# Means from rounded parts in two feed-forward stages, and gate edges exchanged plane by plane

## The diff under test

Rounded totals: ScalarE copies a total to the rounded 32-bit type (`SQR[:, 1]`), VectorE subtracts the copy from the total and rounds the rest (`SQR[:, 2]`), and TensorE sums both parts against a rounded column of 1/512 in two matmuls in place of one in full float32. This is done for all means and variances of the first feed-forward stage, and in the shared stage for all but the first mean. In the feed-forward stage the "back" variance goes from f = 6 to f = 7 and its scaling from 7 to 8, the "ahead" variance from 12 to 13 and its scaling from 13 to 14, and the matmuls of a mean come behind `down`.

Plane-wise edges: the edges of each plane are stored and loaded for themselves, with their own semaphores, two loads per plane in place of twelve for both. The halo matmul of plane 0 comes ahead of plane 1's row tiles and the second image convolution. The image gate's sigmoid is done in halves.

```diff
+    def round_total(act, done, n, e):
+        act.wait_ge(done, n + 1)
+        nc.scalar.activation(SQR[:, 1, :], SQ[:, 0, :], ACT.Copy).then_inc(total_hi, 1)
+
+    def rest_of_total(dve, e):
+        dve.wait_ge(total_hi, e + 1)
+        nc.vector.tensor_tensor(SQR[:, 2, :], SQ[:, 0, :], SQR[:, 1, :].bitcast(F32), ALU.subtract).then_inc(total_lo, 1)
+
+    def mean_of_parts(pe, e):
+        pe.wait_ge(total_lo, e + 1)
+        nc.tensor.matmul(banks[0][:, 0:TC], view(mean_c, 0, [0, P]), SQR[:, 1, :], start=True, stop=False)
+        return nc.tensor.matmul(banks[0][:, 0:TC], view(mean_c, 0, [0, P]), SQR[:, 2, :], start=False, stop=True)
...
+            def exchange(plane):
+
+                for kind in range(2):
+                    sync.wait_ge(pooled[kind][plane], q + 1)
+                for side, rows in ((0, slice(P - PAD, P)), (1, slice(0, PAD))):
+                    at = (side * 2 + plane) * 2 * PAD * EW + EPAD
+                    sync.dma_start(bass.AP(edges_d.tensor, at, [[EW, PAD], [PAD * EW, 2], [1, PN]]),
+                                   pool[rows, :, plane, :]).then_inc(edges_stored[plane], 16)
+                sync.wait_ge(edges_stored[plane], q * 32 + 32)
+                for side, slot in ((0, -QB), (1, QB)):
+                    r = halo_row(side, 0, 0, 0)
+                    src = (side * 2 + plane) * 2 * PAD * EW + EPAD + slot - PAD * SLOTS * QB
+                    sync.dma_start(halo[r:r + 2 * PAD * KS, plane, :],
+                                   bass.AP(edges_d.tensor, src, [[EW, 2 * PAD], [SLOTS * QB, KS], [1, PN]])
+                                   ).then_inc(halo_loaded[plane], 16)
...
@@ gate_tensor, quarter
             plane_tiles(q, 0, 1)
+            plane_tiles(q, 0, 0)
             turn_max(q, 1)
             turn_back(pe, q, 2)
             if not last:
                 turn_piece(pe, q + 1, 0)
-            plane_tiles(q, 0, 0)
             ln_mean(pe, n + 2)
             turn_taps(q, 1)
+            plane_tiles(q, 1, 0)
+            plane_halo(q, 0)
+            image_conv(q, 1)
             plane_tiles(q, 1, 1)
-            image_conv(q, 1)
...
             else:
-                plane_tiles(q, 1, 0)
                 turn_back(pe, q, 3)
-                turn_taps(q, 2)
                 pe.wait_ge(hw_relu, n + 2)
                 ln_var(pe, n + 2)
-                plane_halo(q, 0)
                 plane_halo(q, 1)
+                turn_taps(q, 2)
...
@@ gate_scalar, quarter
             image_relu(q, 0)
+            image_gate(q, 0)
             if not last:
                 keep_turned(act, q + 1, 0)
             keep_weights(act, q, 2)
             ln_square(act, n + 2)
             spread_inverse(act, q, 3)
+            plane_act(q, 0)
...
             else:
                 spread_inverse(act, q + 1, 0)
+                image_relu(q, 1)
+                image_gate(q, 1)
                 spread_scale(act, q, 3)
-                image_relu(q, 1)
                 spread_scale(act, q + 1, 0)
-                image_gate(q)
                 keep_weights(act, q, 3)
-                plane_act(q, 0)
                 plane_act(q, 1)
...
@@ gate_vector, quarter
             keep_mean(q, 1)
+            pool_columns(q, 0)
             quant_scaled(dve, nc.vector, q, 2)
             channel_max(q, 1)
-            pool_columns(q, 0)
-            row_maxima(q)
-            keep_max(q, 1)
+            row_maxima(q, lambda: keep_max(q, 1))
...
@@ ffn_tensor, chunk
+                if back and f == 3:
+
+                    pe.wait_ge(std_ready, n_c(c - 1))
+                    mean_of_parts(pe, c * 4 - 2).then_inc(mean_ready, 1)
+                if back and f == 7:
+                    mean_of_parts(pe, c * 4 - 1).then_inc(var_ready, 1)
+                if ahead and f == 9:
+                    pe.wait_ge(std_ready, nb(c + 1))
+                    mean_of_parts(pe, c * 4).then_inc(mean_ready, 1)
+                if ahead and f == 13:
+                    mean_of_parts(pe, c * 4 + 1).then_inc(var_ready, 1)
...
@@ shared_tensor, chunk
             if ahead:
-                ln_mean(pe, c + (ND0 + 1))
+                if first:
+                    ln_mean(pe, c + (ND0 + 1))
+                else:
+                    pe.wait_ge(normed, c + (ND0 + 2))
+                    mean_of_parts(pe, c * 2 + (SE - 1)).then_inc(mean_ready, 1)
...
@@ shared_dve, chunk
             hidden(c, 0)
+            if ahead:
+                rest_of_total(dve, c * 2 + SE)
             hidden(c, 1)
...
             if ahead:
                 split_lo(dve, c + 1)
                 route(c)
+                if not isinstance(c, int) or c + 2 < NCH:
+                    rest_of_total(dve, c * 2 + (SE + 1))
```

More of the change, by code:

```diff
@@ L100, in metaformer_kernel @@
     mean_w = small("mean_w", [P, P], F32)
+    mean_c = small("mean_c", [P, 1], F32R)
     ident_b = small("ident_b", [P, P], BF16)
@@ L131, in metaformer_kernel @@
     SQ = at("SQ", o + 6272, [P, CT, TC], F32)
+    SQR = at("SQR", o + 6272, [P, CT, TC], F32R)
     sraw = at("sraw", o, [P, NSW // 2, SF], F32)
@@ L332, in ln_var_wide @@
         nc.tensor.matmul(banks[0][:, 0:TC], mean_w[:], SQ[:, 0, :], start=True, stop=True).then_inc(var_ready, 1)
+    total_hi, total_lo, mean_rounded = sem("total_hi"), sem("total_lo"), sem("mean_rounded")
+    def round_total(act, done, n, e):
[8 more added lines that the diff above has]
+        return nc.tensor.matmul(banks[0][:, 0:TC], view(mean_c, 0, [0, P]), SQR[:, 2, :], start=False, stop=True)
     def ln_std_wide(act, n, e):
@@ L669, in n_c @@
         return c * 2 + (NCH + 2) if not isinstance(c, int) or c < NCH - 1 else 3 * NCH - 1
-    x_loaded, edges_stored, halo_loaded = sem("x_loaded"), sem("edges_stored"), sem("halo_loaded")
+    x_loaded = sem("x_loaded")
+    edges_stored, halo_loaded = [[sem(f"{s}{plane}") for plane in range(2)] for s in ("edges_stored", "halo_loaded")]
     pooled = [[sem("column_sums"), sem("row_sums")], [sem("column_maxima"), sem("row_maxima")]]
@@ L726, in quarter @@
             taps(0)
[L728 to L741, removed]
+            exchange(0)
+            exchange(1)
             taps(1)
@@ L755, in gate_sync @@
         sync.wait_ge(wc_stored, 16 * NQ + 16)
-    N_HALO = 16 * 4 * PAD
+    N_HALO = 16 * 2
     def quarters(eng, run):
@@ L822, in plane_tiles @@
             n = CT * QB
[L823 to L827, removed]
+            if kinds and plane == 0 and kind == 1:
+                pe.wait_ge(mean_kept, q + 1)
+            if kinds and plane == 1 and kind == 0:
+                pe.wait_ge(stat_ready, q * 2 + 2)
             if kinds:
@@ L834, in plane_tiles @@
                 nc.tensor.matmul(banks[2 - plane][:, lo * n:hi * n], band[:, kind * KS + t, PAD:PAD + P], src,
-                                 start=t == PAD and kind == 1, stop=False)
+                                 start=t == PAD and kind != plane, stop=False)
         def plane_halo(q, plane):
-            pe.wait_ge(halo_loaded, q * N_HALO + N_HALO)
+            pe.wait_ge(halo_loaded[plane], q * N_HALO + N_HALO)
             pe.wait_ge(halo_w_loaded, N_HALO_W)
@@ L868, in quarter @@
                 turn_piece(pe, q + 1, 0)
-            plane_tiles(q, 0, 0)
             ln_mean(pe, n + 2)
             turn_taps(q, 1)
+            plane_tiles(q, 1, 0)
+            plane_halo(q, 0)
+            image_conv(q, 1)
             plane_tiles(q, 1, 1)
-            image_conv(q, 1)
             if last:
-                plane_tiles(q, 1, 0, range(0, 2))
+                turn_back(pe, q, 3)
                 pe.wait_ge(hw_relu, n + 2)
                 ln_var(pe, nb(0))
-                plane_tiles(q, 1, 0, range(2, 4))
+                plane_halo(q, 1)
                 ln_spread(pe, nb(0))
-                plane_tiles(q, 1, 0, range(4, KS))
-                turn_back(pe, q, 3)
                 turn_taps(q, 2)
-                plane_halo(q, 0)
-                plane_halo(q, 1)
                 turn_taps(q, 3)
             else:
-                plane_tiles(q, 1, 0)
                 turn_back(pe, q, 3)
-                turn_taps(q, 2)
                 pe.wait_ge(hw_relu, n + 2)
                 ln_var(pe, n + 2)
-                plane_halo(q, 0)
                 plane_halo(q, 1)
+                turn_taps(q, 2)
                 turn_piece(pe, q + 1, 1)
@@ L983, in image_relu, with image_gate @@
                                  scale=gscale[:, 0:1]).then_inc(hw_relu, 1)
-        def image_gate(q):
-            act.wait_ge(hw_relu, q * 2 + 2)
-            nc.scalar.activation(GHW[:], GHW[:], ACT.Sigmoid).then_inc(hw_gate, 1)
+        def image_gate(q, j):
+            half = GHW[:, j * TC:(j + 1) * TC]
+            act.wait_ge(hw_relu, q * 2 + (j + 1))
+            nc.scalar.activation(half, half, ACT.Sigmoid).then_inc(hw_gate, 1)
         act.sem_inc(plane_relu, 2)
@@ L1019, in quarter @@
             spread_inverse(act, q, 3)
+            plane_act(q, 0)
             if last:
                 image_relu(q, 1)
```

(40 more changed lines are left out.)

## What the kernel has to compute

```python
x = x + conv0(_ln_c(x))             # triplet gate: pools over C, H, W, a 7x7 conv on each, sigmoid
t = to_tokens(x)
t = t + ffn0(_ln_t(t))              # 512 -> 2048 -> 512, gelu, weights quantized to MXFP4
x = from_tokens(t, x)
x = x + conv1(_ln_c(x))             # a scan along W, forward and back
t = to_tokens(x)
t = t + ffn1(_ln_t(t))              # router, 8 basis networks, and a shared network (silu)
return from_tokens(t, x)

def _ln_t(v, eps=1e-05):            # _ln_c is the same over the channels, with eps=1e-06
    m = jnp.mean(v, axis=-1, keepdims=True)
    s = jnp.var(v, axis=-1, keepdims=True)
    return (v - m) / jnp.sqrt(s + eps)
```

## Where the time went without the edit

| | before |
|---|---|
| median of 3 runs | 1689.97 us (1686.48 to 1690.67) |
| the profiled execution, its time | 1679.34 us |
| its span | 1677.5 us |
| mean granted TensorE clock | 0.948 |
| PE, DVE, ACT, POOL busy in the gate, 34 to 276 us | 177.6, 219.6, 102.6, 86.5 us |
| the same in the first feed-forward stage, 276 to 668 us | 386.2, 298.7, 140.6, 82.9 us |
| the same in the shared stage, 835 to 1050 us | 214.5, 188.6, 85.3, 45.7 us |

### One profiled run, no edit

How to read it: one execution, slowest core, us unless ns; L and a number is a source line. 1 busy time by engine, 2 the same in 40 slices (tenths; PEclk the granted TensorE clock), 3 DMA queues, 4 the chain that set the end, 5 groups by cost and what they waited for, 6 DMA issues and landing times.

```text
span 1677.5 us, 24851 instructions
## 1 busy us (share of the span) xinstructions
PE 1548.8 (92%) x8902; PEld 1482.1 (88%) x8902; DVE 1158.7 (69%) x1665; ACT 512.2 (31%) x787; POOL 251.3 (15%) x171
## 2 busy tenths in 40 slices
PE   3877868999999999799699999999999999999997
PEld 2565657999999999799699999999999999999996
DVE  5898897877787786678789997445444555554454
ACT  2534433334334332577444343211111111101110
POOL 4432431122222120100231220100000000000000
PEclk9857868999999999899799999999999999999998
DMA  7545211000000000100000100312111135555336
GB/s 177 144 96 135 81 44 47 0 1 0 0 0 0 0 0 25 40 24 13 1 20 20 39 19 20 103 42 72 51 49 47 46 87 88 83 72 85 126 38 63
DMA packets 119562, 83.79 MB, mean 50 GB/s; under 512 B 75236, under 2 KB 111574, under 8 KB 119254
## 3 DMA queue, kind: packets, MB, share of 16 engines
q1 hardware_dynamic: 105943, 70.87, 18.5%
q10 hardware_dynamic: 13568, 12.24, 3.2%
HBM read 68.75 MB, written 16.29 MB: 51 GB/s over the span
## 4 chain that ended last, share of the span: by engine, by line
PE 79%; DVE 10%; issue 6%; POOL 2%; ACT 2%; DMA 1%; ACTq 0%; SPq 0%; DVEq 0%; POOLq 0%
PE bank L1668 43%; PE bank L1284 9%; PE bank L1296 9%; PE bank L1479 8%; PE bank L1759 4%; DVE S L348 1%; PE bank L280 1%; PE bank L834 1%; DVE SQ L340 1%; DVE HL L1358 1%; PE bank L1704 1%; DVE amax L615 1%; DVE pool L1104 1%; PE bank L332 1%; DVE gate L1139 1%
## 5 line engine op out<-in xcount | busy, mean ns | idle before, releaser
L1668 PE MATMUL bank<-xhi,kwh 128*128 (+1 forms) x1024 | 350.0, 342 | 0.2 <-DVEq L2176 0.2
L1668 PE MATMUL bank<-xlo,kwh 128*128 (+1 forms) x1024 | 349.3, 341 | 0.0
L1668 PE MATMUL bank<-xhi,kwl 128*128 (+1 forms) x1024 | 349.1, 341 | 0.0
L2113 DVE TENSOR_TENSOR prod<-sgk,bank 128x392 f32<-128x392 f32 x128 | 71.9, 562 | 250.8 <-ACT sgk L2062 250.8
L2062 ACT ACTIVATE sgk<-bank 128x392 f32<-128x392 f32 x128 | 63.8, 499 | 518.4 <-PE bank L1668 495.9
L1668 PEld LDWEIGHTS bank<-xhi,kwh 128*128 128x128 f32 x1024 | 192.5, 188 | 1.2 <-issue 0.7
L1668 PEld LDWEIGHTS bank<-xlo,kwh 128*128 128x128 f32 x1024 | 192.3, 188 | 0.0
L1668 PEld LDWEIGHTS bank<-xhi,kwl 128*128 128x128 f32 x1024 | 192.2, 188 | 0.0
L1296 PE MATMUL bank<-HH,wq 128*128 128x392 f32 x512 | 183.5, 358 | 0.6 <-DVE HL L1358 0.6
L1284 PE MATMUL bank<-XH,wq 128*128 128x392 f32 x512 | 172.1, 344 | 1.6 <-DVE XH L1088 0.9
L1296 PE MATMUL bank<-HL,wq 128*128 128x392 f32 x512 | 173.4, 339 | 0.0
(11 more groups left out here) (223 smaller groups left out, 3078.5 us busy)
## 6 DMA issues: line engine op xcount, KB each, us to landing
coef<-coef_d ACTq DMA_DIRECT2D x60, 196.0 KB, 3.0
cwraw<-in_L_conv_conv_w SPq DMA_DIRECT2D x16, 576.0 KB, 3.8
kraw<-in_L_ffn_w_gate SPq DMA_DIRECT2D x16, 512.0 KB, 3.8
kraw<-in_L_ffn_w_up SPq DMA_DIRECT2D x16, 512.0 KB, 5.1
y_d<-XC SPq DMA_DIRECT2D x8, 784.0 KB, 3.9
fin<-y_d SPq DMA_DIRECT2D x8, 784.0 KB, 10.4
out<-fin SPq DMA_DIRECT2D x32, 196.0 KB, 7.7
X<-in_x SPq DMA_DIRECT2D x12, 392.0 KB, 5.9
```

The costliest lines, as they stand in the source:

```text
L1668: mm = nc.tensor.matmul(dst, w(t), v(t), start=t == 0 and k == 0, stop=t == n - 1 and k == 2)
L2113: nc.vector.tensor_tensor(prod[:, f, :], sgk[:, f, :], banks[2 + f][:, 0:TC], ALU.mult).then_inc(k_prod, 1)
```

## Forecast, written ahead of the run

Different engines bind: TensorE the feed-forward stage, VectorE the gate, with hardly any VectorE room in the shared stage. Savings of 9 + 1 + 6 = 16 us off 1690 us gave 1674 us, range 1666 to 1684 us.

## On the chip

Faster: a run takes 0.55% less time than it did.

| | before | after |
|---|---|---|
| median | 1688.55 us (1686.48 to 1690.67, 4 runs) | 1678.42 us (1677.60 to 1680.97, 4 runs) |
| the profiled execution, its time | 1679.34 us | 1680.97 us |
| its span | 1677.5 us | 1679.2 us |

The ratio after / before is 0.9945, with a 95% interval of 0.9928 to 0.9962: 9.3 us faster, between 6.4 and 12.2 us. The change helps.

What follows compares the result with a forecast made beforehand.

Steps and rivals of the forecast that it cites:

- The feed-forward stage loses 9 us: First feed-forward stage, bound by TensorE: 28 totals as two rounded parts save about 8.4 us, other waits about 1 us more.
- The other 1 us: Feed-forward stage: the mean no longer waits for the 3.24 us scaling of S, less its new subtraction behind VectorE's reciprocal.
- The gate's end is given 6 us earlier: Gate stage: a halo for each plane finishes plane 0 early and removes VectorE's sigmoid wait, 6 us in all.
- 2 us in each of three quarters: Gate: VectorE's 2.89 us wait goes, less about 1 us for a scale spread later; nothing in the last quarter.
- The shared stage keeps 1 us of 3.9: Shared stage: 13 totals save TensorE 3.9 us, but new waits of about 0.4 us in 7 chunks leave 1 us.
- The way to the other side: VectorE binds shared chunks and feed-forward's middle, 1.5 us in 14 chunks; gate loses 3 us a quarter: 1697 us; slower 0.03.

## Looking back

### Why the prediction was right in direction, and where it missed

The main cause of the measured outcome is the first feed-forward stage, which is bound by TensorE (busy for 387.8 of 393.5 us). A total summed over the partitions in full float32 takes 0.66 us there, and the same total as two rounded parts 0.36 us. The stage shrank from 393.5 to 384.5 us in the traces of before and after. In kernels that changed only parts, it was 395.0 us with the gate's order alone, 385.6 us with the rounded totals alone, and 385.6 us with both, on one chip. The Trainium skill, page "FP8 and Floating Point Precision", section "TensorE Precision Notes", says that true float32 goes through the array in four passes; the trace agrees within a tenth, with 0.66 us against 0.178 us for one product of rounded parts, 3.7 times.

The prediction took 16 us off and forecast 1674 us; 9.3 us came off (6.4 to 12.2), and the median was 1678.4 us, inside the range of 1666 to 1684 us. Its steps one by one:

- **The feed-forward stage loses 9 us.** It lost 9.0 us in the first pair of traces, and 9.4 us between two kernels on one chip. The size of one mean (0.36 us) was as forecast, 8.4 us for 28 totals, and TensorE never waited for a subtraction in this stage. The other 1 us came out at 0.6 us, but by luck: the wait of the mean for the scaling of S went, as forecast, and brought 3.4 us, but what took most of it back was not the subtraction behind the reciprocal. TensorE's waits for the two rounded parts of its input at the head of a chunk grew, from 0.9 to 1.7 us and from 0.9 to 2.7 us.
- **The gate's end is given 6 us earlier: this step failed.** It had two faults. The first is that "2 us in each of three quarters" was counted too high. The 2.89 us wait of VectorE did go in all three, but the additions that had waited now run while GpSimd adds up the next total, and they take 6.1 us in place of 3.6 to 4.2 us. With GpSimd's additions cut to 8 of 392 columns, which leaves the rest out of the mean, they took 3.7 us, and a quarter 59.6 us in place of 62.0. So the second and third quarter gained 1.1 to 1.5 us each and the first nothing that shows. In the kernel with the gate's new order alone the feed-forward stage started at 274.9 us, against 276.1 and 277.6 us in the two traces of before: 1.2 to 2.7 us. That kernel took 3.5 us less than the kernel before (1.7 to 5.6). The last quarter gained nothing, as forecast: TensorE's wait for the load of the last taps only grew, from 2.2 to 3.8 us.
- **The second fault is a wait that the prediction didn't see.** The rounded column of 1/512 is made by a 0.15 us cast at the head of the feed-forward stage's list on VectorE, behind a 3.62 us piece of the gate, and TensorE waits for it ahead of its first matmul, long before a mean needs it. With the cast moved to the start of the gate the stage started at 274.7 us in place of 277.7 us, and the kernel took 1675.6 us, 2.8 us less than the changed kernel's 1678.4 us. All that the gate had gained in the start of the feed-forward stage was lost here.
- **The shared stage keeps 1 us of 3.9: mis-sized, with the wrong sign.** The mechanism was as forecast: VectorE had 0.22 us to spare at the end of a chunk, and two subtractions of about 0.57 us were added. The cost of 0.4 us per chunk was too small; it was 0.7 to 0.8 us: the stage went from 240.1 to 241.3 us, and with its totals put back to full float32 it took 239.6 us. None of the 3.9 us that the totals were to save TensorE was left. In one chunk, from the last matmul ahead of the mean to the first product behind it, TensorE took 0.95 us, a wait of 0.33 us included, in place of 0.66 us. Over the stage the six means cost 2.5 us more than before, and the seven variances saved 1.3 us.
- **The way to the other side** was that VectorE would bind every shared chunk and the middle of the feed-forward stage, and that the gate would lose 3 us a quarter. VectorE did bind the shared chunks, at a net loss of 0.2 us each (1.2 to 1.7 us over seven), with a cost of 0.7 to 0.8 us rather than 1.5. In the feed-forward stage and the gate it didn't happen. The 1697 us given for it doesn't follow from its terms: 14 waits of 1.5 us and three times 3 us, against the 13 us that the totals were to save, make about 1707 us.

The sum by what the traces showed: 9.0 us from the feed-forward stage, and 1.2 to 2.7 us from the gate's order, less 3.0 to 3.5 us for the cast and 1.2 to 1.7 us for the shared stage: 5.0 to 7.5 us. The measured 6.4 to 12.2 us overlaps this, but its middle lies 2 to 4 us higher. Where that rest comes from stays open. The untouched basis stage took from 593 to 600 us in the traces, a spread larger than this rest. With the feed-forward stage's rounded totals alone the kernel took 4.7 us less (2.9 to 6.8), and the gate's order alone 3.5 us (1.7 to 5.6). So the split between the two rests on the lengths of the stages in the traces and not on these times.

### What to carry to other kernels

Price a change by the engine that binds in each stage: the same swap of one full matmul for two rounded ones, a copy and a subtraction brought 9 us where VectorE was busy for 76% of the stage (299.5 of 393.5 us), and lost over 1 us where it had 0.22 us of slack at the end of a chunk. When a change adds a small constant, look where its instruction stands in the list of its engine and what the first waiter is: 0.15 us of work cost 3 us by standing behind 3.6 us of something else. And when a wait on one engine is removed, look at what the work behind it will now overlap. Here 1.1 to 1.5 of the 2.9 us were kept in a quarter, and the rest went to two additions on the neighbouring engine.

### What the runs showed of the hardware

VectorE's additions of two float32 tiles are slowed by GpSimd's additions beside them, by much more than I had allowed for. One of 128 x 784 takes 0.96 us alone and up to 2.65 us when it overlaps GpSimd's, and GpSimd's own went from 1.84 to 2.18 us and from 1.01 to 1.62 us. The Trainium skill, page "SBUF — State Buffer", section "SBUF: two separate sides", says that a VectorE instruction with two inputs in SBUF and a GpSimd instruction that reads SBUF exclude each other for the whole instruction; the runs agree, since the four additions took 6.1 us beside GpSimd's two, and 3.7 us once GpSimd's were cut. The single rows show the turns: in the third quarter VectorE's first addition ended 0.84 us after GpSimd's first, GpSimd's second 0.87 us after that, and VectorE's second 0.83 us later still. VectorE's reduction of one input took 3.41 us in all eight times in the changed kernel's gate, each with GpSimd busy beside it, and two of GpSimd's additions beside it took 1.85 and 1.01 us, no longer than elsewhere.

The same kernel differs between chips by more than this change's smaller parts: the kernel before had its median at 1688.04 us on one and at 1681.93 us on another. No trace of it was taken on the first, but the traces of other kernels differ in the basis stage, where VectorE waits for loads: on the first, loads of the 196 KB coefficients left VectorE waiting up to 2.4 to 3.4 us, and TensorE up to 0.9 to 1.9 us, in each of four kernels; on the second, VectorE waited at most 0.4 and 0.7 us in two kernels and TensorE not at all.
